# Attention, one batch a step, interleaved on TensorE with projections and the shared feed-forward

### Which function is being tuned?

```python
x = x + xattn(layernorm(x), ctx_1024, ctx_1024, WQ, WK, WV, Wfc, bfc)
x = x + ffn(layernorm(x), gate_w, Wg, Wu, Wd, Ws_g, Ws_u, Ws_d)

def xattn(Q, K, V, WQ, WK, WV, Wfc, bfc):
    q, k, v = heads(Q @ WQ.T), heads(K @ WK.T), heads(V @ WV.T)
    scores = einsum('bhqd,bhkd->bhqk', q, k) / sqrt(32)
    attn = softmax(where(tril, scores, -inf))
    return merge(einsum('bhqk,bhkd->bhqd', attn, v)) @ Wfc.T + bfc

def ffn(h, gate_w, Wg, Wu, Wd, Ws_g, Ws_u, Ws_d):       # h: (32, 100, 512), 16 experts
    topk_w, topk_idx = top_k(softmax(h @ gate_w.T).T, 12)
    x_tok = take_along_axis(h, topk_idx)                # 384 tokens an expert
    eo = (gelu(x_tok @ Wg.T) * (x_tok @ Wu.T)) @ Wd.T * topk_w     # hidden 1024
    shared = (gelu(h @ Ws_g.T) * (h @ Ws_u.T)) @ Ws_d.T            # hidden 1024
    return scatter_add(eo, topk_idx) + shared
```

### What does the change do?

Attention and feed-forward become one program with hand-laid order and no loops.

- Group 0 is projected first. Steps 0 to 6 carry, beside attention of one batch each, 12 projection pieces a step (a piece is 12 matmuls), so that all groups are projected by the end of step 6. q, k and v are split into halves as they leave PSUM, through a ring of three staging buffers, and stored in DRAM; each batch's q, k and v are loaded from there, k straight into its block-diagonal form (eight DMAs), so its copies on ScalarE and product on GpSimd are gone. One buffer each holds them.
- In the same steps the shared feed-forward's weights are split once and stored as halves in DRAM. Steps 7 to 31 carry six (sometimes five) pieces of the shared feed-forward each, which load the gate and up halves anew for every pass (1 MB a unit, three buffers); the remaining 34 pieces follow step 31, and routing runs beside them.
- A batch's attention is done in one step: scores in two halves of eight heads, softmax, turning and attending. The peak is subtracted by GpSimd, ScalarE's 16 exponentials with sums become two wide ones, and VectorE sums. Attended values pass through a ring, so output projection, second layernorm and the turn of its result are made for 25 tiles of 128 tokens and not for 32 batches.
- PSUM: two banks for scores and attended values, two for turned probabilities, one for projection and turns, three in turn for all pieces.
- The experts keep their order of work; their split weights lie in rings of four units and not in whole sets.

The core of the diff (lines added; the old functions `attention` and `feed_forward` are removed as wholes). `fill` walks every engine through the same list of pieces; removed lines inside these stretches are left out.

```diff
+P1 = 12 * (NG - 1)
+P1_STEPS = NG - 1
...
+def pass_pieces(p):
+    return 2 * FC + 2 * pass_tiles(p)
...
+def before_slot(n, k):
+    if n < P1_STEPS:
+        return 12 * n + 2 * k
+    m = n - P1_STEPS
+    left_out = sum(1 for s in range(P1_STEPS, n) if s % 4 == 1)
+    return P1 + SLOTS_A_STEP * m - left_out + min(k, SLOTS_A_STEP - 1 if n % 4 == 1 else SLOTS_A_STEP)
...
+def kind_of(g, i):
+    return ("kqv" if g == 0 else "qkv")[i // 4], i % 4
...
+def split_at(g, i):
+    return GB * (g - 1) + i // 3 if 1 <= g <= 6 and i % 3 == 2 else None
...
+        def order(projection, gate_up, down):
+            def pieces(first, last):
+                for c in range(first, last):
+                    if c < P1:
+                        projection(1 + c // 12, c % 12)
+                        continue
+                    p = max(q for q in range(NP) if PASS_PIECE[q] <= c)
+                    j = c - PASS_PIECE[p]
+                    if j < 2 * FC:
+                        gate_up(p, j // 2, j % 2)
+                    else:
+                        down(p, (j - 2 * FC) // 2, j % 2)
+            def fill(n, k):
+                pieces(before_slot(n, k), before_slot(n, k + 1))
...
+            def store_stage(use, hi, lo, rows, width):
+                sp.wait_ge(st_lo, use + 1)
+                s = use % NST
+                for dst, side in ((hi, stage.hi), (lo, stage.lo)):
+                    sp.dma_start(dst, side[0:rows, s, 0:width].bitcast(f32)).then_inc(st_out[s], 16)
+            def projection(g, i):
+                m, j = kind_of(g, i)
+                use = N.stage["C", 12 * g + i]
+                if m == "v":
+                    rows = slice((GB * g + j) * SQ, (GB * g + j + 1) * SQ)
+                    store_stage(use, t.v_hi[rows, :], t.v_lo[rows, :], SQ, D)
+                else:
+                    hi, lo = (t.k_hi, t.k_lo) if m == "k" else (t.q_hi, t.q_lo)
+                    cols = slice(g * GT, (g + 1) * GT)
+                    store_stage(use, hi[:, j, cols], lo[:, j, cols], P, GT)
+                u = split_at(g, i)
+                if u is not None:
+                    if u < 2 * FC:
...
+            def load_unit(u):
+                s = u % NW
+                if u >= NW:
+                    sp.wait_ge(bank_full, N.bank["U", u - NW] + 1)
+                for dst, src in ((gu.hi, t.gu_hi), (gu.lo, t.gu_lo)):
+                    sp.dma_start(dst[:, s, :].bitcast(f32), src[u % FC, :, :]).then_inc(gu_in[s], 16)
...
+            def load_kq(n):
+                if n % GB == 0:
+                    stores_before(sp, max(N.stage["C", 12 * (n // GB) + i] for i in range(12)
+                                          if kind_of(n // GB, i)[0] != "v"))
+                ge(sp, S_full, 2 * n)
+                cols = slice(n * SQ, (n + 1) * SQ)
+                for dst, src in ((kbd.hi, t.k_hi), (kbd.lo, t.k_lo)):
+                    for j in range(HC):
+                        q = slice(DK * j, DK * (j + 1))
+                        sp.dma_start(dst[q, j, :, :].bitcast(f32), src[q, :, cols]).then_inc(kq_in, 16)
+                for dst, src in ((qb.hi, t.q_hi), (qb.lo, t.q_lo)):
+                    sp.dma_start(dst[:, :, :].bitcast(f32), src[:, :, cols]).then_inc(kq_in, 16)
+            def load_v(n):
+                if n % GB == 0:
+                    stores_before(sp, N.stage["C", 12 * (n // GB) + 11])
+                ge(sp, PV_full, 2 * n)
+                rows = slice(n * SQ, (n + 1) * SQ)
+                for dst, src in ((vb.hi, t.v_hi), (vb.lo, t.v_lo)):
+                    sp.dma_start(dst[:, :].bitcast(f32), src[rows, :]).then_inc(v_in, 16)
...
+            for n in range(B):
+                if n == P1_STEPS:
+                    sp.wait_ge(bank_full, FRONT_USES)
+                    stores_before(sp, len(N.stage) - 1)
+                    sp.wait_ge(ctx_lo, GB * NG)
+                    for u in range(NW):
+                        load_unit(u)
+                    for dst, src in ((dn.hi, t.dn_hi), (dn.lo, t.dn_lo)):
+                        sp.dma_start(dst[:, :, :].bitcast(f32), src.rearrange("f p n -> p f n")).then_inc(dn_in, 16)
...
+            def lower(n, half_):
+                pool.wait_ge(shifted, 2 * n + half_ + 1)
+                pool.tensor_tensor(heads(half_), heads(half_),
+                                   peak[:, half_, :].unsqueeze(2).broadcast_to([SQ, HH, SQ]),
+                                   ALU.subtract).then_inc(lowered, 1)
...
+            def projected(g, i):
+                m = N.bank["C", 12 * g + i]
+                use = N.stage["C", 12 * g + i]
+                rows, width = (SQ, D) if kind_of(g, i)[0] == "v" else (P, GT)
+                act.wait_ge(bank_full, m + 1)
+                stage_free(act, use)
+                copy(stage.hi[0:rows, use % NST, 0:width], R[m % 3][0:rows, 0:width]).then_inc(st_hi, 1)
...
+            def gate_up(p, f, which):
+                if which:
+                    return
+                u, n = FC * p + f, pass_tokens(p)
+                act.wait_ge(bank_full, N.bank["G", u] + 1)
+                ge(act, h_lo, u - 1)
+                nc.scalar.activation(hg[:, u % 2, 0:n], R[N.bank["G", u] % 3][:, 0:n], ACT.Gelu).then_inc(gelu_done, 1)
+                if f:
+                    hidden_high(p, f - 1)
...
+            def exponentials(n, half_):
+                act.wait_ge(lowered, 2 * n + half_ + 1)
+                s = probs[:, half_ * HH * SQ:(half_ + 1) * HH * SQ]
+                nc.scalar.activation(s, s, ACT.Exp, scale=DK ** -0.5).then_inc(exped, 1)
+            def turned_high(n, pair):
+                act.wait_ge(T_full, 2 * n + pair + 1)
+                ge(act, PV_full, 2 * n + pair)
+                copy(pT.hi[:, :, :], T[0:SQ, :, 0:HC * SQ]).then_inc(pT_hi, 1)
...
+            def masks(n, half_):
+                dve.wait_ge(S_full, 2 * n + half_ + 1)
+                if half_ == 0:
+                    ge(dve, T_full, 2 * n)
                 nc.vector.tensor_tensor(
...
+                    heads(half_).rearrange("p (c j) k -> p c j k", j=HC),
+                    A[0:SQ, :, 0:HC * SQ].rearrange("p c (j k) -> p c j k", j=HC),
+                    mask[:, :].unsqueeze(1).unsqueeze(1).broadcast_to([SQ, 2, HC, SQ]),
                     ALU.add).then_inc(masked, 1)
...
+                dve.wait_ge(masked, 2 * n + half_ + 1)
+                ge(dve, lowered, 2 * n + half_ - 1)
+                nc.vector.tensor_reduce(peak[:, half_, :], heads(half_), AX.X, ALU.max).then_inc(shifted, 1)
+            def sums(n, half_):
+                dve.wait_ge(exped, 2 * n + half_ + 1)
+                ge(dve, normed, 2 * n + half_ - 1)
+                nc.vector.tensor_reduce(total[:, half_, :], heads(half_), AX.X, ALU.add).then_inc(summed, 1)
+                dve.wait_ge(summed, 2 * n + half_ + 1)
+                nc.vector.reciprocal(total[:, half_, :], total[:, half_, :]).then_inc(inverted, 1)
+            def turned_low(n, pair):
+                dve.wait_ge(pT_hi, 2 * n + pair + 1)
+                low_part(nc.vector, pT.lo[:, :, :], T[0:SQ, :, 0:HC * SQ], pT.hi[:, :, :]).then_inc(pT_lo, 1)
...
+            for n in range(B):
+                i = tile_of_step(n)
+                masks(n, 0)
+                fill(n, 0)
+                masks(n, 1)
+                fill(n, 1)
+                sums(n, 0)
+                fill(n, 2)
+                sums(n, 1)
+                if i is not None:
+                    residual(i)
+                turned_low(n, 0)
+                if i is not None:
+                    scale_x2(i)
+                fill(n, 3)
+                turned_low(n, 1)
+                fill(n, 4)
+                if i is not None:
+                    x2T_split(i)
+                fill(n, 5)
...
+            def bank_free(m):
+                if m < 3:
+                    return
+                kind, j = N.kind[m - 3]
+                if kind == "C":
+                    pe.wait_ge(st_lo, N.stage["C", j] + 1)
+                elif kind == "T":
+                    pe.wait_ge(xT_lo, j + 1)
+                elif kind == "G":
+                    pe.wait_ge(gelu_done, j + 1)
+                elif kind == "U":
+                    pe.wait_ge(mult_done, j + 1)
+                else:
+                    pe.wait_ge(y_added, j + 1)
...
+            def gate_up(p, f, which):
+                u, n = FC * p + f, pass_tokens(p)
+                use = N.bank["GU"[which], u]
+                if f == 0 and not which:
+                    pe.wait_ge(x2T_lo, PASS_TILE[p + 1])
+                if not which:
+                    pe.wait_ge(gu_in[u % NW], 32 * (u // NW + 1))
+                bank_free(use)
+                for k in range(KC):
+                    o = (which * KC + k) * P
+                    last = product(nc, R[use % 3][:, 0:n], gu, xT2[p % 2], (slice(None), u % NW, slice(o, o + P)),
+                                   (slice(None), k, slice(0, n)), k == 0, k == KC - 1)
```

(232 more changed lines are left out.)

1783 lines of the change are left out of this document (744 added, 1039 removed).

### What does the profiler show before the change?

One profiled execution on the slowest core, in us unless ns is written; L12 is line 12 of the kernel. 1 busy time (PEld: TensorE's weight loads), 2 busy tenths in 40 slices (PEclk: granted clock), 3 DMA queues, 4 the chain that ended last, 5 costly groups with the idle time before them and its releaser, 6 DMA issues.

```text
span 2021.3 us, 28831 instructions
## 1 busy us (share of the span) xinstructions
PE 1867.3 (92%) x9756; PEld 1668.0 (83%) x9756; DVE 1106.6 (55%) x1700; ACT 937.3 (46%) x2380; POOL 501.3 (25%) x490
## 2 busy tenths in 40 slices
PE   6788897888888869999999999999999999999996
PEld 5677676767777648899999999999999999999996
DVE  5778778787877854322222354454445455554441
ACT  4767667566666643111111344444444444444431
POOL 2434434343344420040000111111111111111100
PEclk9899898999989879999999999999999999999998
DMA  4102122121211224231113355555555555555521
GB/s 154 33 32 96 33 81 75 51 68 49 97 33 62 92 99 166 68 65 63 63 63 125 104 156 151 152 156 152 155 156 156 151 150 151 155 156 156 156 53 16
DMA packets 93134, 209.69 MB, mean 104 GB/s; under 512 B 10408, under 2 KB 29864, under 8 KB 93068
## 3 DMA queue, kind: packets, MB, share of 16 engines
q1 hardware_dynamic: 77292, 170.43, 26.4%
q0 software_dynamic: 15776, 38.40, 8.4%
HBM read 163.38 MB, written 45.40 MB: 103 GB/s over the span
## 4 chain that ended last, share of the span: by engine, by line
PE 61%; DVE 1%; ACT 1%; POOL 0%; issue 0%; ACTq 0%
PE psG L80 7%; PE psG L82 7%; PE psG L81 7%; PE psU L82 7%; PE psU L81 7%; PE psU L80 7%; PE psY L80 6%; PE psY L81 6%; PE psY L82 6%; PE psY L1202 1%; DVE h_lo L87 0%; DVE hg L1366 0%; POOL out L1139 0%; ACT h_hi L1240 0%; ACT hg L1264 0%
## 5 line engine op out<-in xcount | busy, mean ns | idle before, releaser
L1264 ACT ACTIVATE hg<-psG 128x384 f32<-128x384 f32 (+1 forms) x192 | 95.2, 496 | 615.4 <-PE psU L82 615.4
L1366 DVE TENSOR_TENSOR hg<-psU,hg 128x384 f32<-128x384 f32 (+1 forms) x192 | 108.2, 563 | 469.2 <-ACT hg L1264 469.2
L80 PE MATMUL psY<-dn_hi,h_hi 128*128 128x512 f32 x584 | 229.6, 393 | 2.1 <-DVE h_lo L87 2.1
L82 PE MATMUL psY<-dn_hi,h_lo 128*128 128x512 f32 x584 | 230.7, 395 | 0.0
L81 PE MATMUL psY<-dn_lo,h_hi 128*128 128x512 f32 x584 | 230.1, 394 | 0.0
L447 ACT ACTIVATE probs<-probs,peak 100x100 f32<-100x100 f32 x512 | 186.5, 367 | 87.2 <-DVE peak L637 86.4
L87 DVE TENSOR_TENSOR gu_lo<-gu_raw,gu_hi 128x1024 fp32r<-128x1024 f32 x135 | 165.5, 1226 | 45.1 <-ACT gu_hi L1240 45.1
L1125 POOL DMA_INDIRECT xg<-after_attention_normed,idx_gather x48 | 48.8, 1016 | 549.6 <-PE psY L1202 535.3
L87 DVE TENSOR_TENSOR h_lo<-hg,h_hi 128x384 fp32r<-128x384 f32 (+1 forms) x192 | 108.4, 564 | 122.4 <-ACT h_hi L1240 122.4
L353 POOL TENSOR_TENSOR probs<-probs,total 100x800 f32<-100x800 f32 x64 | 97.6, 1524 | 312.3 <-DVE total L642 312.3
L1240 ACT ACTIVATE h_hi<-hg 128x384 fp32r<-128x384 f32 (+1 forms) x192 | 101.8, 530 | 128.8 <-DVE hg L1366 128.8
(11 more groups left out here) (168 smaller groups left out, 4791.3 us busy)
## 6 DMA issues: line engine op xcount, KB each, us to landing
gu_raw<-in_wgu SPq DMA_DIRECT2D x135, 512.0 KB, 4.1
dn_raw<-in_wdn SPq DMA_DIRECT2D x136, 256.0 KB, 3.2
xin<-in_x SPq DMA_DIRECT2D x32, 200.0 KB
craw<-in_ctxT SPq DMA_DIRECT2D x8, 800.0 KB, 7.1
xres<-in_x SPq DMA_DIRECT2D x32, 200.0 KB
after_attention<-x SPq DMA_DIRECT2D x32, 200.0 KB
after_attention_normed<-xn SPq DMA_DIRECT2D x32, 200.0 KB
normed_turned_hi<-x2T_hi SPq DMA_DIRECT2D x8, 800.0 KB, 5.9
```

What stands on the lines that cost most here:

```text
L80: nc.tensor.matmul(out, lhs.hi[li], rhs.hi[ri], start=first, stop=False)
L82: return nc.tensor.matmul(out, lhs.lo[li], rhs.hi[ri], start=False, stop=last)
L1264: nc.scalar.activation(hg[:, f % 2, 0:n], G[f % 2][:, 0:n], ACT.Gelu).then_inc(gelu_done, 1)
L1366: nc.vector.tensor_tensor(hg[:, f % 2, 0:n], U[f % 2][:, 0:n], hg[:, f % 2, 0:n], ALU.mult)\
```

### What were the times without the change?

| | |
|---|---|
| median of 3 runs (lowest to highest) | 2026.28 us (2020.72 to 2027.85) |
| profiled execution, span | 2021.3 us |
| TensorE matmul busy | 1867.3 us (92%) |
| TensorE weight load busy | 1668.0 us (83%) |
| VectorE busy | 1106.6 us (55%) |
| ScalarE busy | 937.3 us (46%) |
| GpSimd busy | 501.3 us (25%) |
| HBM read, written | 163.38 MB, 45.40 MB |

### What happened to the run time?

The edit saved 1.1% of the run time.

The changed kernel takes 2003.7 us (median of 4 runs, 1999.36 to 2008.02) against 2026.35 us before: a ratio of 0.9894, 95% interval 0.987 to 0.9918, or 23 us faster. The profiled executions span 2006.2 us and 2021.3 us.

A forecast was written before the change was run, and what follows sets the result against it. TensorE was taken to bound the whole kernel. Dense packing saves 178 us, stalls take back 38 + 21 + 12 = 71 us, a net gain of 107 us: 2026 - 107 = 1919 us, range 1840 to 1990.

The forecast's parts named there:

- TensorE bounds the kernel, attention isn't dense: Whole kernel: TensorE is the bound; attention's own work is about 585 of 759 us, the rest start, waits and half clock.
- Densely packed, start, attention and shared passes are 1005 us: Ahead of the experts: 20 + 565 + 420 = 1005 us where before they end at 1183, 178 us less.
- The change removes 20 us of work, 84 output matmuls among it: In attention: 84 output matmuls and some turns go, 20 us.
- Stalls of 71 us: Ahead of the experts: 1.5 us in 25 steps, 3 us in 7 projection steps, 12 us for group 0 and routing.
- VectorE and GpSimd are not the limit: In a 24 us step: VectorE at about 14 us and GpSimd at 9 us do not limit.
- The other side: one in-order queue of small transfers, stores that block ScalarE, and half clock at each gap, 192 us of stall and 2040 us: 32 steps stalling 6 us each, 192 us against the 178 us saved, giving 2040 us; slower had chance 0.10.
- The experts (827 us) keep their work and their bound: In the experts: 827 us, with work and bound unchanged.

### Why the gain was a fifth of the forecast

The forecast was 1919 us (1840 to 1990), 107 us faster; the changed kernel takes 2003.7 us, 23 us faster (ratio 0.9894, 0.987 to 0.9918). The direction was right, the size was not, and the time lies above the range.

**The main cause.** Ahead of the experts TensorE has 931 us of work at full clock where it had 952; 19 of the 21 us come from 25 output projections of 128 tokens for 32 of 100 (84 matmuls of 512 columns fewer). That is the whole gain: the experts took 838 us and take 840, and waits together with half clock took 231 us of the time before the experts and take 235. Interleaving did fill attention's old gaps with the shared feed-forward, and the new order opened others of the same sum. Five edits that leave TensorE's matmuls as they are brought the kernel from 2004 to 1904 us, with waits and half clock at 132 us. So the missing time was waiting, and these were its parts, each by its edit alone and good to about 6 us. They sum to 101 us as all five together gave, though in the 25 later steps the single gains overlap (some 80 us in sum, 54 us together). Two of the edits, those on GELU and on the weights' loads, change the result and show a cost, not a remedy.

- Three staging buffers, 28 us. ScalarE waits for a store to land, and in-order VectorE and GpSimd carry the wait on to the low half of the context: 6 waits of TensorE, 30.6 us, in the seven projection steps. With a fourth buffer they were 15.0 us, and one of the first six steps fell from 47 to 43 us.
- Ten q and k issues in one block of 6.4 us on SyncE's queue, 26 us. A base tile's load stood behind them, VectorE waited up to 7.6 us for it with the softmax behind it. The same ten issues spread over the step took the five longest steps behind the first shared one from 28 to 34 us down to 25 to 28.
- 60 function table loads of 1.28 us, 24 us. Exponentials and GELU now alternate on ScalarE, where before each had a phase of its own and the whole kernel had 2 loads. With a copy for the GELU, which takes ScalarE as long without its load, the steps that no block disturbed fell by about 1.5 us each.
- Loading the split shared weights anew for each pass, 18 us, of which 15 us lie in the pieces behind the last attention step.
- GpSimd's order in the projection steps, 5 us, within its uncertainty: there most of the wait moved to the next link.

**Step by step.**

- "TensorE bounds the kernel, attention isn't dense": right. Before, 128 us of attention's 744 us ran at half clock, which cost 64 us, and about 146 us were waits.
- "Densely packed, start, attention and shared passes are 1005 us": 59 us too high. The measured work is 931 us, with the 15 us of start 946. The main reason is that attention's own work was put at 585 us and is 534. The prediction shows no sum for the 585 us. The likely source, not shown, is the attended-value matmuls: in the trace before, nearly half of them ran at half clock and started 0.33 us apart, the others 0.18 us, and all 384 of them charged at 0.33 us would be 58 us too much. This error hid part of the next one.
- "The change removes 20 us of work, 84 output matmuls among it": right, 21 us.
- "Stalls of 71 us": the step that failed. Above the dense 946 us stand 220 us: 19 in group 0 (the forecast had 12 for this and the routing together), 62 in the seven projection steps (forecast 21), 108 in the 25 later steps (forecast 38), and 31 in the last pieces. The forecast added up one batch's softmax chain by the durations of its links (some 10 us, against 9 us of pieces), as if every engine were free when its turn came. Where it was free, that was near: in the undisturbed steps 12, 20 and 27 TensorE began to turn probabilities 11.7 us after the scores, with 11.2 us of its own work before it, and the step stood 2.6 us above its work, where 1.5 us had been taken. The six steps that weren't, the first shared one and the five with a late base tile, hold 47 of the 108 us. VectorE was busy for 334 of 662 us, ScalarE for 313 and GpSimd for 221, and still each carried waits on, since each has one order for softmax, splits and pieces. And a wait was charged at its length, where half clock behind it added 65 us to 170.
- "VectorE and GpSimd are not the limit": right by their busy time, and of no help for that reason.
- "The other side: one in-order queue of small transfers, stores that block ScalarE, and half clock at each gap, 192 us of stall and 2040 us": the mechanism that came true in the queue, the stores and the half clock, with 170 us above the work in those 32 steps (5.3 us each, and not 6) and 220 us in all. What one buffer for q, k and v costs was not tried. Slower than before was given one chance in ten. The time came out at 2004 us and not 2040, since the dense sum had been 59 us too high.
- "The experts (827 us) keep their work and their bound": right, with 838 us before and 840 us after; the 827 us is 11 us short of the trace, and the forecast doesn't use it.

The granted clock shows its two levels, 1.2 and 2.4 GHz, directly: after a wait of 4.86 us, matmuls of 400 columns started 0.33 us apart and those of 512 columns 0.43 us, and once the granted clock was back at its upper level, 0.18 and 0.23 us. The Trainium skill, page TensorE: Matmul & The Clock Gate, section Part 1: The HAM clock gate, says that the throttled state, at half rate, is the default and that activity releases it. This trace agrees: the lower level stands behind the wait of 4.86 us and ends while matmuls run. Ahead of the experts half clock cost 67 us before and 65 us after.

### What carries over to other kernels?

Interleaving puts every engine's own order between two streams of work: a forecast for it has to follow each in-order engine and queue through one step, waits included, and not compare busy times. Look for blocks (ten issues of 0.6 us) ahead of a short load that another stream needs, for rings whose stores need longer to land than the ring takes to come round, and for functions of two table sets that now alternate. When a wait names an engine that had been idle itself, follow it back: here the named engine was two to four links away from the cause, and cutting the last link moved the wait and gained 5 us, where a fourth buffer at the head of the chain gained 28.

### What did the hardware show beyond the forecast?

- In the block of q and k loads, whose rows are 400 bytes long, each issue holds SyncE's queue for 0.6 us, and so did the base tile's issue right behind them (0.62 us at 491.30 us); spread over the step most of them still took 0.54 to 0.63 us each. Away from them most issues of 256 and 512 KB take 0.32 to 0.43 us on the same queue. What gained the 26 us was their order, not their cost.
- A function table load takes 1.283 us each time, and 60 of them stand in this kernel. The Trainium skill, page ScalarE: Activation LUTs, section What ACT_TABLE_LOAD costs, gives about 1283 ns for the load, which this trace confirms, and about 1380 ns of drain with it, which the trace doesn't show: the load at 484.32 us began within 0.02 us of the end of the copy before it, and the exponential started at 485.62 us, 0.02 us after the load. The measurement decides: 1.3 us a switch here. Without the 60 loads, 77 us of ScalarE's time, the kernel took 24 us less, so most of that time stood off the chain that TensorE waits for. The Trainium skill, page ScalarE: Activation LUTs, section Rules for kernel authors, says to do all of one set before switching; the kernel before did so with 2 loads, the changed one has 62, and the 24 us agree with the rule.
- The transfers weren't the limit at a DMA share of 0.73 and 233 GB/s: with a fourth staging buffer the same steps ran at 0.79 and 252 GB/s, and with all five edits at 0.81 and 259 GB/s.
